# Attention, then eight experts: the rows behind each expert's end picked by a product, results by token in long runs, the last chunk in halves, and idle products ahead of two stages

## The diff under test

- The 21 rows are no longer gathered from `by_rank`. VectorE compares every row's place with the 21 source places (`tail_hit`, 0 or 1, 128 x 672 values), and TensorE multiplies these with the rows held in SBUF, in 32 products (128 rows x 21 by 128 x 130, fp32). ScalarE copies the 21 rows out of PSUM, and they are written to `by_rank` as before. For this the rows of all quarters stay in SBUF, in one pair of arrays `pay`, which also takes over the role of `x1_all`.
- The slot number is now token-major within a partition, so each partition's part of a load of `by_slot` is one run of 4 KB in place of four of 1 KB.
- In the last quarter ScalarE turns out the normalised rows and the copy of the turned rows for the router, in place of VectorE.
- The last chunk's second product, copy, transposes, weighting and scatters go in two halves.
- Idle products: 8 in place of 16 ahead of the FFN, and behind the writing of the 21 rows instead of ahead of it; 6 new ones between the last scatters and the loads' sums.

```diff
-        x1_all = sb("x1_all", [P, NT, E])
+        pay = [sb(f"pay{k}", [P, NT, ROWF]) for k in range(2)]
-        meta = sb("meta", [P, NE, BLOCK, 2])
+        meta_to = sb("meta_to", [P, NE, BLOCK], I32)
+        meta_w = sb("meta_w", [P, NE, BLOCK])
         xg = [sb(f"xg{i}", [P, 4, ROWF]) for i in range(2)]
...
-            slot_rows = by_slot.rearrange("(t p k) d -> p t (k d)", p=P, k=2)
+            slot_rows = by_slot.rearrange("(p t k) d -> p t (k d)", p=P, k=2)
...
+            for k in range(2):
+                step(nc.gpsimd.iota(pay[k][:, :, TO:TO + 1], pattern=[[2, NT], [0, 1]], base=k, channel_multiplier=2 * NT,
+                                    allow_small_or_imprecise_dtypes=True))
...
-                nc.gpsimd.tensor_copy(pay[1][:, :, 0:E], pay[0][:, :, 0:E])
-                for k in range(2):
-                    own(nc.gpsimd.tensor_copy(pay[k][:, :, TO:TO + 1].bitcast(I32),
-                                              ids[:, k, it * ST:(it + 1) * ST].unsqueeze(2)))
+                tiles = slice(it * ST, (it + 1) * ST)
+                nc.gpsimd.tensor_copy(pay[1][:, tiles, 0:E], pay[0][:, tiles, 0:E]).then_inc(pay_copied, 1)
+                pool.wait_ge(pay_copied, it + 1)
                 pool.wait_ge(rows_ready, it + 1)
                 pool.wait_ge(rank_zeroed, 16)
                 settle(pool)
                 for k in range(2):
-                    for t in range(ST):
+                    for t in range(it * ST, (it + 1) * ST):
                         pool.indirect_dma_start(out=by_rank, in_=pay[k][:, t, :], in_offset=None,
                                                 out_offset=bass.IndirectOffsetOnAxis(ap=row_idx[:, k, t:t + 1], axis=0)
                                                 ).then_inc(rows_sent, 16)
-                own(nc.gpsimd.tensor_copy(x1_all[:, it * ST:(it + 1) * ST, :], pay[0][:, :, 0:E]))
-                pool.wait_ge(rows_sent, (it + 1) * 2 * ST * 16)
             pool.wait_ge(tails_known, 1)
-            pool.indirect_dma_start(out=tail_rows[:], out_offset=None, in_=by_rank,
-                                    in_offset=bass.IndirectOffsetOnAxis(ap=tail_from[0:NP, :], axis=0)
-                                    ).then_inc(tails_loaded, 16)
-            pool.wait_ge(tails_loaded, 16)
+            pool.wait_ge(tails_copied, 1)
             pool.indirect_dma_start(out=by_rank, in_=tail_rows[:], in_offset=None,
                                     out_offset=bass.IndirectOffsetOnAxis(ap=tail_to[0:NP, :], axis=0)
                                     ).then_inc(tails_sent, 16)
+            pool.wait_ge(slots_known, 1)
+            pool.wait_ge(rows_sent, ITERS * 2 * ST * 16)
             pool.wait_ge(tails_sent, 16)
...
-                own(nc.gpsimd.tensor_copy(meta[:, c].bitcast(I32), xg[c % 2][:, :, TO:TO + 2].bitcast(I32)))
+                nc.gpsimd.tensor_copy(meta_to[:, c].unsqueeze(2), xg[c % 2][:, :, TO:TO + 1])
+                own(nc.gpsimd.tensor_copy(meta_w[:, c].unsqueeze(2), xg[c % 2][:, :, WEIGHT:WEIGHT + 1]))
-                scatter(c)
+                    pool.wait_ge(y_ready, c + 1)
+                    settle(pool)
+                    scatter(c, range(BLOCK))
+            for i in range(2):
+                pool.wait_ge(y_ready, NE + i)
+                settle(pool)
+                scatter(NE - 1, range(BLOCK // 2 * i, BLOCK // 2 * (i + 1)))
...
+            act.wait_ge(y_ln_turned, ITERS)
+            nc.scalar.copy(y_ln_t[:], bank[:, 0, :]).then_inc(y_ln_t_copied, 1)
+            act.wait_ge(shift2_ready, 1)
+            for t in range(ST):
+                ins = nc.scalar.activation(pay[0][:, NT - ST + t, 0:E], y_ln[:, t, :], ACT.Identity,
+                                           bias=shift2[:, t:t + 1], scale=rstd[:, t:t + 1])
+            ins.then_inc(x1_ready, 1)
             weigh(ITERS - 1)
+            act.wait_ge(tails_ready, 1)
+            nc.scalar.copy(tail_rows[:], SLOTS[4][0:NP, 0:ROWF]).then_inc(tails_copied, 1)
...
-            def second_product(c):
+            def second_product(c, slot, cols):
                 pe.wait_ge(gelu_done, (c + 1) * FC)
                 for f in range(FC):
-                    last = nc.tensor.matmul(SLOTS[4], w2_g[c % 2][:, f, :], h_t[c % 2][:, f, :],
+                    last = nc.tensor.matmul(slot, w2_g[c % 2][:, f, :], h_t[c % 2][:, f, cols],
                                             start=(f == 0), stop=(f == FC - 1))
                 last.then_inc(chunk_done, 1)
-            def turn_out(c):
+            def turn_out(c, slot, tiles):
+                for t in tiles:
+                    last = nc.tensor.transpose(slot[:, t * P:(t + 1) * P], y_t[:, t * P:(t + 1) * P], ident[:])
+                last.then_inc(y_turned, 1)
+            pe.wait_ge(hits_known, 1)
+            pe.wait_ge(x1_ready, ITERS)
+            pe.wait_ge(pay_copied, ITERS)
+            for k in range(2):
+                for t in range(NT):
+                    last = nc.tensor.matmul(SLOTS[4][0:NP, 0:ROWF], tail_hit[:, k, t, :], pay[k][:, t, :],
+                                            start=(k == 0 and t == 0), stop=(k == 1 and t == NT - 1))
+            last.then_inc(tails_ready, 1)
+            pe.wait_ge(rows_sent, ITERS * 2 * ST * 16)
+            pe.wait_ge(tails_sent, 16)
+            keep_clock_up(8)
+            turn_rows(0)
+            first_product(0)
+            for c in range(NE - 1):
+                turn_rows(c + 1)
+                second_product(c, SLOTS[4], ALL_ROWS)
+                first_product(c + 1)
                 pe.wait_ge(y_copied, c + 1)
                 if c > 0:
                     pe.wait_ge(y_ready, c)
-                for t in range(BLOCK):
-                    last = nc.tensor.transpose(SLOTS[5][:, t * P:(t + 1) * P], y_t[:, t * P:(t + 1) * P], ident[:])
-                last.then_inc(y_turned, 1)
-            pe.wait_ge(slots_known, 1)
-            pe.wait_ge(rows_sent, ITERS * 2 * ST * 16)
-            keep_clock_up(16)
-            turn_rows(0)
-            first_product(0)
-            for c in range(NE):
-                if c + 1 < NE:
-                    turn_rows(c + 1)
-                second_product(c)
-                if c + 1 < NE:
-                    first_product(c + 1)
-                turn_out(c)
+                turn_out(c, SLOTS[5], range(BLOCK))
+            second_product(NE - 1, SLOTS[4][:, 0:CHUNK // 2], LOW_ROWS)
+            second_product(NE - 1, SLOTS[0][:, 0:CHUNK // 2], HIGH_ROWS)
+            pe.wait_ge(y_copied, NE)
+            pe.wait_ge(y_ready, NE - 1)
+            turn_out(NE - 1, SLOTS[5], range(BLOCK // 2))
+            pe.wait_ge(y_copied, NE + 1)
+            turn_out(NE - 1, SLOTS[1], range(BLOCK // 2, BLOCK))
             pe.wait_ge(gelu_done, NE * FC)
-            pe.wait_ge(y_ready, NE)
+            pe.wait_ge(y_ready, NE + 1)
             for at, n, _ in SUMS:
-                nc.tensor.matmul(sum_of(at, n), ident[:], x1_all[:, at:at + n, :], start=True, stop=False)
+                nc.tensor.matmul(sum_of(at, n), ident[:], pay[0][:, at:at + n, 0:E], start=True, stop=False)
+            for i in range(2):
+                pe.wait_ge(slots_sent[i], NE // 2 * BLOCK * 16)
+            keep_clock_up(6)
...
             last_it = ITERS - 1
             first_norm(last_it)
-            take_turned(last_it)
-            second_norm(last_it)
+            dve.wait_ge(rstd_ready, last_it * 2 + 2)
+            nc.vector.scalar_tensor_tensor(out=shift2[:], in0=mv[:, 0:ST, 0], scalar=-1.0, in1=rstd[:, 0:ST],
+                                           op0=ALU.mult, op1=ALU.mult).then_inc(shift2_ready, 1)
             choose(last_it)
             take_ranks(last_it)
-            for e in range(NE - 1):
-                ins = nc.vector.tensor_scalar(slot_add[:, e, :], slot_j[:], ends[:, e:e + 1], skips[:, e:e + 1],
-                                              ALU.is_ge, ALU.mult)
-            own(ins)
-            own(nc.vector.tensor_reduce(slot_f[:], slot_add[:].rearrange("p e j -> p j e"), AX_X, ALU.add))
-            nc.vector.tensor_tensor(slot_row[:], slot_f[:], slot_j[:], ALU.add).then_inc(slots_known, 1)
-            nc.vector.tensor_tensor(tail_t[:, 0], ends[:, 0:NE - 1], tail_j[:], ALU.add)
-            own(nc.vector.tensor_tensor(tail_t[:, 1], counts[:, 0:NE - 1], tail_at[:], ALU.add))
-            own(nc.vector.tensor_tensor(tail_t[:], tail_t[:], tail_is[:].unsqueeze(1).broadcast_to([P, 2, NE - 1]), ALU.mult))
-            own(nc.vector.tensor_reduce(tail_pos[:], tail_t[:], AX_X, ALU.add))
-            nc.vector.tensor_copy(tail_to[:], tail_pos[:, 1:2])
-            own(nc.vector.scalar_tensor_tensor(out=tail_t[:, 0], in0=ends[:, 0:NE - 1], scalar=tail_pos[:, 0:1],
-                                               in1=skips[:, 0:NE - 1], op0=ALU.is_le, op1=ALU.mult))
-            own(nc.vector.tensor_reduce(tail_skip[:], tail_t[:, 0], AX_X, ALU.add))
```

(115 more changed lines are left out.)

## The program it belongs to

```python
x = layernorm(x + attention_with_relative_bias(x))       # bias is added after the softmax
# the second layer, xf = x as (2048, 128):
topk_vals, topk_idx = top_k(xf @ Wr.T, 2)
w = softmax(topk_vals)
sort_idx = argsort(topk_idx.reshape(-1))                 # 4096 (token, expert) pairs in the order of experts
rev, sw = sort_idx // 2, w.reshape(-1)[sort_idx]
chunks = xf[rev].reshape(8, 512, 128)                    # equal chunks, one for each set of weights
h = gelu(einsum('ecd,edf->ecf', chunks, W1))
eo = einsum('ecf,efd->ecd', h, W2).reshape(4096, 128)
x = layernorm(x + zeros(2048, 128).at[rev].add(eo * sw[:, None]))
```

## Baseline

| what | us |
|---|---|
| median of 3 runs (lowest, highest) | 399.04 (398.61, 400.01) |
| the profiled execution: its own time, and its span in the trace | 398.49, 396.7 |
| attention's last exponential ends | 259.6 |
| last quarter's row numbers and weights ready; its 8 row scatters issued; landed | 277.2; 278.0 to 288.0; 289.3 |
| counts of the experts on VectorE; places of the 21 rows known | 277.5; 281.4 |
| first chunk's rows in SBUF | 298.6 |
| last chunk: its second product starts; its results weighted; its four scatters issued | 360.9; 367.2; 368.1 to 372.9 |
| results by slot loaded: the first load issued, landed | 374.2, 378.2 |
| end of the sums | 387.2 |

### Its profile

One profiled execution on the slowest core, in us unless ns is written; L12 is line 12 of the kernel. 1 busy time (PEld: TensorE's weight loads), 2 busy tenths in 40 slices (PEclk: granted clock), 3 DMA queues, 4 the chain that ended last, 5 costly groups with the idle time before them and its releaser, 6 DMA issues.

```text
span 396.7 us, 5586 instructions
## 1 busy us (share of the span) xinstructions
PE 335.7 (85%) x2166; PEld 109.8 (28%) x2167; DVE 128.4 (32%) x453; ACT 270.5 (68%) x321; POOL 117.5 (30%) x157
## 2 busy tenths in 40 slices
PE   7889999999999999999999999923057999997580
PEld 4422223221222121222221222203013445543240
DVE  4835123326424016222007132056301232423032
ACT  2599999999999999999999999911002233222013
POOL 9002420202002502003502003512741266655422
PEclk9999999999999999999999999995578999999777
DMA  4685379920020123000100000100102245431253
GB/s 143 181 254 120 109 269 382 321 77 1 15 71 15 43 80 113 0 2 13 42 2 0 2 0 15 40 2 1 47 24 66 86 130 158 112 109 40 64 182 107
DMA packets 23161, 34.08 MB, mean 86 GB/s; under 512 B 2702, under 2 KB 17532, under 8 KB 23004
## 3 DMA queue, kind: packets, MB, share of 16 engines
q1 hardware_dynamic: 17484, 16.62, 14.7%
q0 software_dynamic: 5216, 16.35, 12.2%
q10 hardware_dynamic: 432, 0.72, 0.6%
HBM read 13.12 MB, written 14.27 MB: 69 GB/s over the span
## 4 chain that ended last, share of the span: by engine, by line
ACT 41%; PE 38%; DVE 6%; DMA 5%; POOL 4%; issue 3%; DVEq 0%; ACTq 0%; POOLq 0%; SPq 0%
ACT probs L603 40%; PE bank L675 10%; PE s L869 7%; PE s L875 6%; PE s L666 5%; PE s L909 2%; POOL by_rank L495 2%; POOL by_slot L531 2%; PE bank L707 1%; DVE qk_max L934 1%; PE bank L693 1%; DMA v_aug<-by_slot 1%; DMA xt_sb<-in_x_t 1%; PE s L637 1%; DMA xg<-by_rank,slot_row 1%
## 5 line engine op out<-in xcount | busy, mean ns | idle before, releaser
L603 ACT ACTIVATE probs<-s 128x1024 f32<-128x1024 f32 x256 | 236.6, 1176 | 5.4 <-PE s L666 3.6
L675 PE MATMUL bank<-probs,v_aug 128*16 128x512 f32 x1024 | 134.6, 597 | 2.0 <-ACT probs L603 0.9
L613 ACT ACTIVATE probs<-s 128x512 f32<-128x512 f32 x32 | 19.1, 597 | 65.4 <-PE s L869 65.4
L495 POOL DMA_INDIRECT by_rank<-pay,row_idx x32 | 31.4, 982 | 86.3 <-DVE pay L1127 77.8
L666 PE MATMUL s<-q_all,toep 64*128 64x512 bf16 x256 | 45.6, 385 | 4.5
L666 PE MATMUL s<-q_all,k_all 64*128 64x512 bf16 x256 | 42.8, 383 | 3.5 <-ACT probs L603 1.1
L531 POOL DMA_INDIRECT by_slot<-xt_sb,meta x32 | 30.9, 967 | 25.0 <-DVE xt_sb L1217 15.1
L869 PE MATMUL s<-xt_sb,w_g 128*128 128x512 f32 x64 | 30.4, 620 | 0.9 <-DVE xt_sb L1207 0.9
L875 PE MATMUL s<-probs,w_g 128*128 128x512 f32 x64 | 29.5, 603 | 0.5 <-ACT probs L613 0.5
L675 PEld LDWEIGHTS bank<-probs,v_aug 128*16 128x16 f32 x1024 | 16.8, 94 | 41.8 <-issue 38.5
L666 PEld LDWEIGHTS s<-q_all,toep 64*128 64x128 bf16 x256 | 11.0, 92 | 60.3 <-ACT probs L603 56.6
(11 more groups left out here) (174 smaller groups left out, 290.5 us busy)
## 6 DMA issues: line engine op xcount, KB each, us to landing
by_rank<-xg POOLq DMA_DIRECT2D x1, 8580.0 KB, 28.2
w_g<-in_w SPq DMA_DIRECT2D x16, 256.0 KB, 3.0
q_all<-part SPq DMA_DIRECT2D x24, 128.0 KB, 5.0
toep<-in_bias_toeplitz SPq DMA_DIRECT2D x1, 2048.0 KB, 9.5
v_aug<-by_slot SPq DMA_DIRECT2D x4, 512.0 KB, 5.6
k_all<-part SPq DMA_DIRECT2D x12, 128.0 KB, 2.4
toep<-part SPq DMA_DIRECT2D x12, 128.0 KB, 2.9
xb<-in_x_rows POOLq DMA_DIRECT2D x1, 1024.0 KB, 7.3
```

The lines of the kernel that those rows point to most:

```text
L495: pool.indirect_dma_start(out=by_rank, in_=pay[k][:, t, :], in_offset=None, out_offset=bass.IndirectOffsetOnAxis(ap=row_idx[:, k, t:t + 1] ...
L603: nc.scalar.activation(probs[:, at:at + size, :], held[:, 0:size, :], ACT.Exp, scale=SCALE).then_inc(probs_ready, 1)
L613: nc.scalar.activation(h_t[c % 2][:, f, :], SLOTS[f], ACT.Gelu).then_inc(gelu_done, 1)
L675: last = nc.tensor.matmul(bank[OW * hh:OW * hh + VW, u % 2, :], v_aug[:, b * KC + c, h * VW:(h + 1) * VW], probs[:, (GH * m + hh) % RING, ...
```

## On the chip

The kernel now needs 0.7% less time.

| | before | changed |
|---|---|---|
| median of 12 runs each (lowest, highest), us | 399.51 (398.46, 401.02) | 397.45 (395.54, 398.20) |
| ratio of the changed kernel to the one before, 95% interval | | 0.993 (0.9911 to 0.995) |
| profiled execution: own time, span, us | 398.49, 396.7 | 397.50, 395.8 |

The account below looks back on a forecast made before the run. After the attention, each hand-over between stages in a row was taken to bound the time. 399.0 - 2.2 - 0.6 + 0.4 - 0.4 - 0.6 = 395.6 us, range 393.4 to 398.2.

Parts of the forecast that it names:

- the main term: From the 21 rows to the first chunk: no read back, products pick the rows, chunk in at 296.4 not 298.6, -2.2 us.
- the first chunk's clock: First chunk's products: idle products standing nearer keep full clock, credited with a third of 1.9 us, -0.6 us.
- the longer runs in the loads: Loads at the end, 4.03 us to the first: longer runs save about 0.4 us.
- the halves: Last chunk in two halves: saves nothing, GpSimd's chunk 6 scatters set the pace; one more GpSimd start, +0.4 us.
- ScalarE's share: Last norm: ScalarE's work worth at most 0.3 us, mostly behind the products; not counted in the sum.
- The feared way: Products for the 21 rows stay at half clock, 0.45 us each; first chunk at 301.2, about 401.5 us; slower given 0.06.
- The gap behind the idle products: Ahead of the first chunk's products: TensorE still idles some 3.7 us after the idle products.
- The clock at the sums: Loaded sums, starting at clock 0.50 and taking 7.23 us: six idle products may raise it in a third of cases, -0.6 us.

## Review

### Why the prediction was right in its total, and where its steps missed

Predicted were 395.6 us and a range of 393.4 to 398.2; measured were 397.45 us, and 2.8 us of gain where 3.4 us were forecast. The direction and the mechanism of the main term held. But that term was too large, the terms for the first chunk's clock and for the longer runs in the loads brought nothing, the halves had the wrong sign, and ScalarE's share, which the sum put at nothing, counted. That the total came out near is in part luck: these errors ran against each other.

The main cause is the shorter way of the 21 rows: they are no longer read back from DRAM (2.19 us) but picked by TensorE while the last row scatters are under way. It is the largest part that every trace shows. From the experts' counts to the first chunk's transposes the time fell by 1.44 us in the two profiled executions (21.30 to 19.86 us). Over all eight kernels that were profiled it is 19.9 to 20.9 us with this part (five kernels, mean 20.35) and 21.3 to 21.6 us without it (three, mean 21.40), so 1.05 us on average. With this part alone the kernel is faster by a ratio of 0.9972 (0.9946 to 0.9998), about 1.1 us; with this part alone undone the whole gain is gone (1.0014, 0.9986 to 1.0042).

The rest adds up from the same eight traces. ScalarE's share in the last norm and router gives 0.4 us (attention's end to the counts: 16.16 to 16.18 us in the five kernels with it, 16.56 to 16.60 us in the three without). The halves give 0.42 us. The sums with the six idle products ahead of them are 0.8 us shorter on average (8.41 against 9.21 us), by chance of the run: in the profiled execution it was 1.78 us, more than the rows gave there. The first chunk, at half clock for longer, takes 0.3 us back on average (8.23 against 7.94 us), 1.45 us in the profiled execution. Together this is 2.4 us of the 2.8 us measured (2.0 to 3.6 by the interval). The rows undone cost 3.4 us by the ratios, and in that kernel's trace 2.5 us of loss came from a slower first load and from the clock at the sums, not from the rows. The sums alone differ by 3.0 us from trace to trace, so single traces do not settle such parts to a few tenths.

**The 21 rows, predicted -2.2 us: right mechanism, size too large.** The forecast was: comparisons of 3 us, products of about 9 us, 2.4 us to write the rows and 3.8 us to gather the chunk (its own steps come to 296.2 us where it wrote 296.4). The 32 products took 8.71 us, and 8.97 to 9.72 us in the four other kernels with them. They began at half clock in all five, for 2.9 to 5.0 us where the forecast had 3.5 us. The feared way, in which they stay at half clock at 0.45 us each, did not come: at full clock 25 records, two to a product, took 2.94 us, which is 0.24 us a product. What was undersized is the hand-over behind them: from the products' end to the landing of the rows 3.17 us instead of 2.4, with a 0.27 us copy on ScalarE and 0.84 us until GpSimd started; and 0.81 us from that landing to the gather's start on GpSimd, where the kernel before needed 0.27 us. The comparisons took 0.5 us more than forecast. The written 21 rows, 11 KB, took 1.99 us from issue to landing. The Trainium skill, page DMA: Bandwidth & Descriptors, section Anatomy of one DMA — SWDGE (gpsimd) path, gives a transfer a fixed cost of about 2 us, mostly the wait for the confirmation of the last byte. With 1.99 us for this write and 2.19 us for the read that went, the trace agrees.

**The clock in the first chunk, predicted -0.6 us: failed.** The step was that the idle products, standing nearer to the first chunk, keep its full clock in a third of cases. In the four traces of kernels with eight idle products behind the writing of the rows, the clock was at half when the first chunk's products began, each time, as it was in the three kernels with the old placing. First transposes to second product took 7.38, 7.75, 8.85 and 8.95 us there, and 7.50, 8.09 and 8.23 us in those three: no gain, and no sure loss. The gap behind the idle products, feared at 3.7 us, was only 0.7 to 2.3 us. The forecast overlooked the one ahead of them, 290.77 to 294.07 us in the changed kernel, in which the rows are copied and written. Both gaps count: in two of the four traces the clock had fallen before the eight idle products ended, in the other two it held through them and fell 0.4 and 0.9 us ahead of the first chunk's products. With idle products in both gaps this stretch took 5.89 us and the kernel 392.66 us, a ratio of 0.9829 (0.9795 to 0.9863). That is about 4 us below the changed kernel, more than the whole change gained.

**The halves, predicted +0.4 us: wrong sign.** The step was that they only add a start of GpSimd. In the kernel before, the last chunk's results came at 367.19 us, 0.18 us before GpSimd's scatter ended, and its next scatter began 0.90 us behind them; the gap was not 0.30 but 0.72 us. In most places of these traces GpSimd's next transfer starts 0.7 to 0.9 us after what it waited for. With the halves the first results came at 366.52 us, well before the scatter ahead ended, and the gap is 0.31 us; with the last chunk in one piece it is 0.72 us again, 11.51 us of scatters instead of 11.09. That the restart is hidden when the wait is over early enough is read from these gaps.

**Long runs in the loads, predicted -0.4 us: failed.** Over slices of 1 us the four loads move at up to 406 GB/s instead of up to 384, and land 5.4 us after their issue in the median instead of 5.6. But the sums wait for the first load, and that took 4.12 us instead of 4.03; over the eight traces it took 3.99 to 4.12 us in six, with long runs and short, and 5.07 and 5.28 us in one of each.

**ScalarE's share, put at nothing in the sum: undersized.** It was held to be worth at most 0.3 us and mostly hidden behind the products. The stage is 0.4 us shorter in all five traces that have it.

**The clock at the sums, predicted -0.6 us as a third of 1.8: about right.** Of five traces with the six idle products the sums took 7.16 us in two, and 8.72, 8.86 and 10.16 us in three; in the three without them 8.94, 9.07 and 9.63 us. Without the six products the changed kernel is at 0.9967 (0.9944 to 0.9991); added alone to the kernel before they gave 1.0006 (0.9977 to 1.0035). The Trainium skill, page TensorE: Matmul & The Clock Gate, section What's actually happening, says that the monitor of the clock does not start anew with a kernel, so that the point of change varies from run to run. The traces are in line with it, as the same six products were followed by full clock in two and by half clock in three; no run here tests the reason.

### What to carry to other kernels

Count the idle stretch of TensorE ahead of idle products as well as behind them: eight of them with 3.3 us of idleness ahead did not keep the clock for the next stage in any of four traces, while 14 in that gap and 16 behind it did in the one trace taken. A small transfer that goes gives back less than its own time when the way around it brings new hand-overs: of the 2.19 us of the read, 1.0 to 1.4 us were gained, so price the restart of each engine that takes over (0.7 to 0.9 us on GpSimd in most places here). A result that arrives just before an engine is free can still be late for it by that restart; splitting the producer gained 0.42 us here.

### What was not expected of the hardware

The attention is bound by ScalarE and untouched by the change, yet its end moved between 259.45 and 262.42 us over eight traces. The granted clock of TensorE early on goes with it: with none of it lost between 10 and 30 us it ended at 260.51 to 260.77 us (three traces), with a fall between 20 and 30 us at 262.19 to 262.42 us (three), with a fall that began before 15 us at 259.45 and 259.54 us (two). The stretches of the kernel before and of the changed kernel:

```profile
20.00:25.00 5.00, 3.40 (x25) 0.69 (x26) 3.05 (x6) 5.00 (x7) 0.00 (x0) 1.00 0.66 175
```

```profile
20.00:25.00 5.00, 3.48 (x16) 0.47 (x16) 2.99 (x6) 4.03 (x6) 0.00 (x0) 0.72 0.61 156
```

This is the +1.42 us of the first stage above, half the size of the change's whole gain, and it is no part of the change: the kernel before with nothing but the six idle products added, which stand behind the attention, also ended it at 262.42 us. That the clock's fall causes the difference was not tried. Why an early fall ends sooner than none is open.

GpSimd's gather behind the written rows began 0.27 us after the landing in the kernel before (`294.82 0.27 issue` in its chain), and 0.81 to 0.83 us after it in the kernels that have two more waits, long since over, between the write and the gather. That these waits make the difference was not tried.
